# Attention scores on 50 contraction rows in two 64-row halves of the TensorE array

## The edit

The operands' four partial products (high and low part of q with high and low part of k, 64 rows, then 32 rows of zeros, then two rows for the maximum) become three: q high with k high, q low with k high, q high with k low, 48 rows, and the two rows of the maximum follow at once. This 50-row operand is laid out twice, at partition 0 and at partition 64. The keys are copied to both halves; the queries are split, the first 512 of the group to the lower half, the other 512 to the upper. The two matmuls of `scores` use one half each, and the units of the maximum alternate between the halves. All units of a slot are now issued between `scores` and `p_v`; before, one stood there and the rest behind `p_v`. A group's load is ten DMAs (before: six), the maximum's way back four (before: two).

```diff
-ZROW, MROW = 64, 96
-SROWS = MROW + 2
+KROWS = 3 * HD
+SROWS = KROWS + 2
+HALF = QC // 2
+ROWS = 64
...
     def operands(i):
         ks[i] = sb(f"ks{i}", [P, SK], F32R)
-        qs[i] = sb(f"qs{i}", [P, QC], F32R)
+        qs[i] = sb(f"qs{i}", [P, HALF], F32R)
...
+    def piece_of(step):
+
+        j, piece = divmod(step // 2, PIECES)
+        return j, piece, step % 2
...
     def load(sp, h, i):
...
-        for part in range(2):
-            sp.dma_start(ks[i][2 * HD * part:2 * HD * (part + 1), :].bitcast(F32),
-                         k.k_dram[part, bass.ds(HD * g, HD), :].partition_broadcast(2)
-                         ).then_inc(loaded[i], 16)
-            src = k.q_dram[part, bass.ds(REP * HD * g, REP * HD), :].rearrange("(h d) q -> d h q", h=REP)
-            for row in (HD * part, HD * (part + 2)):
-                sp.dma_start(qs[i][row:row + HD, :].bitcast(F32).rearrange("d (h q) -> d h q", h=REP),
-                             src).then_inc(loaded[i], 16)
+        if isinstance(h, int) and h == 0:
+            sp.wait_ge(fixed_rows, 2 * (i + 1))
+        for half in range(2):
+            at = ROWS * half
+            for row, part, n in ((0, 0, 2), (2 * HD, 1, 1)):
+                sp.dma_start(ks[i][at + row:at + row + n * HD, :].bitcast(F32),
+                             k.k_dram[part, bass.ds(HD * g, HD), :].partition_broadcast(n)
+                             ).then_inc(loaded[i], 16)
+            for row, part in ((0, 0), (HD, 1), (2 * HD, 0)):
+                src = k.q_dram[part, bass.ds(REP * HD * g + HALF // S * HD * half, HALF // S * HD), :]
+                sp.dma_start(qs[i][at + row:at + row + HD, :].bitcast(F32).rearrange("d (h q) -> d h q", q=S),
+                             src.rearrange("(h d) q -> d h q", d=HD)).then_inc(loaded[i], 16)
...
     def rows_step_pe
-        j, piece = divmod(step, PIECES)
-        pe.matmul(bank[:, 0:PIECE], qs[i % FOUR][0:MROW, P * j:P * (j + 1)],
-                  ks[i % FOUR][0:MROW, STARTS[piece]:STARTS[piece] + PIECE],
+        j, piece, half = piece_of(step)
+        rows = slice(ROWS * half, ROWS * half + KROWS)
+        pe.matmul(bank[:, 0:PIECE], qs[i % FOUR][rows, P * j:P * (j + 1)],
+                  ks[i % FOUR][rows, STARTS[piece]:STARTS[piece] + PIECE],
                   start=True, stop=True).then_inc(rows_ready, 1)
...
         def scores(h, i, t):
...
                 mm = pe.matmul(score_bank[s % 2][0:keys(t), 512 * half:512 * (half + 1)],
-                               ks[i % FOUR][0:SROWS, P * t:P * t + keys(t)],
-                               qs[i % FOUR][0:SROWS, 512 * half:512 * (half + 1)], start=True, stop=True)
+                               ks[i % FOUR][ROWS * half:ROWS * half + SROWS, P * t:P * t + keys(t)],
+                               qs[i % FOUR][ROWS * half:ROWS * half + SROWS, :], start=True, stop=True)
...
         def slot(h, i, t, last):
             scores(h, i, t)
             steps = row_steps(FOUR * h + i, i, t, last)
-            for g, ii, step in steps[:1]:
+            for g, ii, step in steps:
                 rows_step(g, ii, step, last and ii == FOUR - 1)
             p_v(h, *divmod(TILES * i + t - 1, TILES))
-            for g, ii, step in steps[1:]:
-                rows_step(g, ii, step, last and ii == FOUR - 1)
```

More of the change, by code:

```diff
@@ L63 @@
 AT_WT = AT_XN + 32 * KB
+AT_PROBS = AT_WORK + 44672
 AT_GATE = 181 * KB
@@ L586, in attend @@
     assert base[0] - k_base(nc) <= AT_EARLY_END
-    assert base[0] - k_base(nc) >= AT_RES
     operands(2)
-    assert base[0] - k_base(nc) >= AT_XN
+    assert base[0] - k_base(nc) <= AT_XN
+    base[0] = k_base(nc) + AT_XN
     operands(3)
+    base[0] = k_base(nc) + AT_PROBS
     vg = [sb(f"vg{i}", [P, TILES, 2 * HD], F32) for i in range(2)]
@@ L633, in attend @@
     TURNS = GROUPS // FOUR
+    LOADS = 16 * 10
     MOVES = 16 * (REP + 1)
-    FIXED = 3 * FOUR + 4
+    FIXED = 2 * FOUR + 4
     AHEAD = TILES + 6
@@ L720, in fix_rows @@
     def fix_rows(pool, i):
[L721 to L724, removed]
+        for low in (32, 96):
+            nc.gpsimd.memset(ks[i][low:low + 32, :].bitcast(F32), 1.0).then_inc(fixed_rows, 1)
+        pool.wait_ge(fixed_rows, 2 * (i + 1))
     def gpsimd(pool):
@@ L805, in put_max @@
             for n, src in enumerate((max_hi, max_lo)):
-                row = MROW + n
-                sp.dma_start(qs[i % FOUR][row:row + 1, :].bitcast(F32).rearrange("o (j q) -> o j q", j=NQ),
-                             src[i % 2][:].bitcast(F32)).then_inc(max_loaded[i % FOUR], 16)
+                for half in range(2):
+                    row = ROWS * half + KROWS + n
+                    sp.dma_start(qs[i % FOUR][row:row + 1, :].bitcast(F32).rearrange("o (j q) -> o j q", q=P),
+                                 src[i % 2][NQ // 2 * half:NQ // 2 * (half + 1), :].bitcast(F32)
+                                 ).then_inc(max_loaded[i % FOUR], 16)
         def put_pv(h, i):
@@ L888, in rows_step_pe @@
             return
-        if isinstance(g, int) and g < 2 and step == 0:
-            pe.wait_ge(fixed_rows, 3 * (g + 1))
         if step == 0:
-            pe.wait_ge(loaded[i % FOUR], 24 * (g - i % FOUR) + 96)
-        j, piece = divmod(step, PIECES)
-        pe.matmul(bank[:, 0:PIECE], qs[i % FOUR][0:MROW, P * j:P * (j + 1)],
-                  ks[i % FOUR][0:MROW, STARTS[piece]:STARTS[piece] + PIECE],
+            pe.wait_ge(loaded[i % FOUR], LOADS * (g // FOUR + 1) if isinstance(g, int)
+                       else LOADS // FOUR * (g - i % FOUR) + LOADS)
+        j, piece, half = piece_of(step)
+        rows = slice(ROWS * half, ROWS * half + KROWS)
+        pe.matmul(bank[:, 0:PIECE], qs[i % FOUR][rows, P * j:P * (j + 1)],
+                  ks[i % FOUR][rows, STARTS[piece]:STARTS[piece] + PIECE],
                   start=True, stop=True).then_inc(rows_ready, 1)
@@ L903, in scores @@
             if t == 0:
-                pe.wait_ge(max_loaded[i % FOUR], 32 * (h + i // FOUR + 1))
+                pe.wait_ge(max_loaded[i % FOUR], 64 * (h + i // FOUR + 1))
             s = TILES * i + t
@@ L1021, in rows_step_dve @@
             return
-        nc.vector.tensor_reduce(piece_max[i % 2][:, step:step + 1], bank[:, 0:PIECE], AX.X, ALU.max
+        j, piece, half = piece_of(step)
+        at = (NQ // 2 * half + j) * PIECES + piece
+        nc.vector.tensor_reduce(piece_max[i % 2][:, at:at + 1], bank[:, 0:PIECE], AX.X, ALU.max
                                 ).then_inc(rows_free, 1)
@@ L1077, in vector @@
             if i == 2:
-                dve.wait_ge(max_loaded[FOUR - 1], 32 * TURNS)
+                dve.wait_ge(max_loaded[FOUR - 1], 64 * TURNS)
             nc.vector.tensor_copy(parts[0][:], w[:]).then_inc(w_hi, 1)
```

## The program it belongs to

```python
x = x + xattn(layernorm(x), ctx, ctx, Wq, Wk, Wv, Wo)
#   scores = einsum('bhqd,bhkd->bhqk', q, k) * 16 ** -0.5 ; probs = softmax(scores) ; out = probs @ v
#   4 query heads share one key head: 4 batches x 8 key heads = 32 groups of 4 x 256 = 1024 queries
x = x + ffn(layernorm(x))   # 16 experts of 56, top 2 of a softmax over the gate's logits
```

## The kernel as it stood

| what | before |
|---|---|
| median of three runs | 1145.43 us |
| span of the profiled execution | 1120.1 us |
| TensorE matmuls busy | 1045.8 us (93%) |
| TensorE weight loads busy (they overlap the matmuls) | 667.8 us (60%) |
| VectorE busy | 748.7 us (67%) |
| ScalarE busy | 536.1 us (48%) |
| DMA, mean over the span | 58 GB/s |
| the chain of work that ended last | TensorE 86%, VectorE 5%, DMA 3% |

### One profiled run, no edit

The page is one execution under the profiler, slowest core; times in us unless marked ns, Lnnn a source line. Parts: engine busy times, 40 slices in busy tenths (PEclk is TensorE's granted clock), DMA queues, the critical chain, the costliest instruction groups (busy, mean ns, idle before and its releaser), DMA issues.

```text
span 1120.1 us, 21007 instructions
## 1 busy us (share of the span) xinstructions
PE 1045.8 (93%) x7136; PEld 667.8 (60%) x7136; DVE 748.7 (67%) x1474; ACT 536.1 (48%) x661; POOL 86.5 (8%) x144
## 2 busy tenths in 40 slices
PE   5999489499999999999999999999999999989998
PEld 4788377355545545555554554554555554879997
DVE  5544157378858878876887887887788886843433
ACT  2344132256646656654665665665566667221111
POOL 6300002200000100010010010000001010100000
PEclk8999779699969999996999999999899999989999
DMA  4665526201000110110110111011010102000001
GB/s 169 203 205 177 169 84 238 77 24 32 29 29 28 55 36 27 38 46 18 40 42 29 37 50 32 27 47 42 26 39 30 31 14 80 13 1 20 19 0 39
DMA packets 45625, 65.41 MB, mean 58 GB/s; under 512 B 9572, under 2 KB 27620, under 8 KB 45560
## 3 DMA queue, kind: packets, MB, share of 16 engines
q1 hardware_dynamic: 45560, 64.70, 18.2%
HBM read 49.20 MB, written 13.11 MB: 56 GB/s over the span
## 4 chain that ended last, share of the span: by engine, by line
PE 86%; DVE 5%; DMA 3%; issue 3%; SPq 1%; ACT 1%; DVEq 0%; ACTq 0%
PE psum L894 23%; PE psum L919 21%; PE psum L91 20%; PE psum L907 17%; DMA tok<-in_ctx_dram 2%; PE psum L319 2%; DVE piece_max L1022 2%; DVE tok L520 1%; DMA qs<-max_lo 1%; SPq L807 1%; PE psum L887 1%; SPq L798 0%; DVE stats L512 0%; DVE tokTlo L470 0%; PE psum L370 0%
## 5 line engine op out<-in xcount | busy, mean ns | idle before, releaser
L1022 DVE TENSOR_REDUCE piece_max<-psum 128x1 f32<-128x402 f32 x1024 | 554.6, 571 | 173.6 <-PE psum L894 160.8
L987 ACT ACTIVATE probs<-psum 128x1024 f32<-128x1024 f32 (+1 forms) x416 | 425.6, 1023 | 309.1 <-PE psum L907 309.1
L894 PE MATMUL psum<-ks,qs 96*128 96x402 f32 x1024 | 379.5, 400 | 13.5 <-DVE piece_max L1022 13.1
L894 PEld LDWEIGHTS psum<-ks,qs 96*128 96x128 f32 x1024 | 184.1, 194 | 199.6 <-DVE piece_max L1022 122.0
L907 PE MATMUL psum<-qs,ks 98*128 98x512 f32 (+1 forms) x832 | 270.8, 407 | 15.4 <-DMA qs<-max_lo 15.4
L919 PE MATMUL psum<-probs,vg 128*32 128x256 f32 (+1 forms) x3328 | 273.1, 401 | 0.8 <-ACT probs L987 0.5
L907 PEld LDWEIGHTS psum<-qs,ks 98*128 98x128 f32 (+1 forms) x832 | 156.7, 193 | 24.4 <-issue 22.9
L919 PEld LDWEIGHTS psum<-probs,vg 128*32 128x32 f32 (+1 forms) x3328 | 66.5, 109 | 135.6 <-issue 124.8
L470 DVE TENSOR_TENSOR tokTlo<-psum,tokThi 128x512 fp32r<-128x512 f32 (+1 forms) x60 | 38.2, 668 | 47.8 <-ACT tokThi L395 47.4
L740 POOL COPY vg<-v 128x192 f32 (+1 forms) x64 | 15.3, 269 | 652.7 <-PE psum L919 652.7
L1453 DVE SCALAR_TENSOR_TENSOR gated<-tanh,psum 128x256 f32<-128x256 f32 x28 | 11.8, 421 | 72.1 <-ACT tanh L1427 72.1
(11 more groups left out here) (151 smaller groups left out, 743.8 us busy)
## 6 DMA issues: line engine op xcount, KB each, us to landing
ks<-k_parts SPq DMA_DIRECT2D x64, 200.1 KB
tok<-in_ctx_dram SPq DMA_DIRECT2D x12, 1024.0 KB, 5.5
qs<-q_parts SPq DMA_DIRECT2D x128, 64.0 KB
k_parts<-outhi SPq DMA_DIRECT2D x12, 256.0 KB, 2.2
k_parts<-outlo SPq DMA_DIRECT2D x12, 256.0 KB, 2.7
tok<-in_x_dram SPq DMA_DIRECT2D x2, 1024.0 KB, 5.4
q_parts<-outhi SPq DMA_DIRECT2D x8, 256.0 KB, 2.6
q_parts<-outlo SPq DMA_DIRECT2D x8, 256.0 KB, 2.8
```

The costliest lines, as they stand in the source:

```text
L894: pe.matmul(bank[:, 0:PIECE], qs[i % FOUR][0:MROW, P * j:P * (j + 1)], ks[i % FOUR][0:MROW, STARTS[piece]:STARTS[piece] + PIECE], start=Tr ...
L987: nc.scalar.activation(probs[s % FOUR][0:keys(t), :], score_bank[s % 2][0:keys(t), :], ACT.Exp, scale=HD ** -0.5).then_inc(probs_ready, 1)
L1022: nc.vector.tensor_reduce(piece_max[i % 2][:, step:step + 1], bank[:, 0:PIECE], AX.X, ALU.max).then_inc(rows_free, 1)
```

## Measured

The kernel with the change took 1340.13 us, the median of four runs (1337.44 to 1350.87), against 1142.49 us before (four runs): a ratio of 1.178, 95% interval 1.169 to 1.186. It became slower by 198 us, where faster by 87 us was forecast.

A forecast was written before the change was run, and what follows sets the result against it. The prediction took TensorE as the attention stage's limit before the change and VectorE after it. A saving of 416 x (1.68 - 1.45), about 95 us, less a little for low-clock spells, gave 1058 us, between 1008 and 1118.

The forecast's parts named there:

- The gain at full clock: Attention stage: score matmuls and neighbouring units use different array rows; a slot falls from 1.68 to about 1.45 us.
- The sum that gave 1058 us: Whole kernel: 416 x (1.68 - 1.45), about 95 us saved, less a little for low-clock spells.
- a little: Taken off the saving of about 95 us for spells at the low clock; the prediction gave it no number.
- the slower side: Attention stage: TensorE waits for VectorE and its clock falls to 0.50; slower by over 1% had chance 0.07.
- The 1165 us: Kernel time if the 0.50 clock level, brought on by TensorE waiting for VectorE, holds over half the attention stage.
- the saving of 95: Attention stage: 416 slots x (1.68 - 1.45) us, about 95 us, before the allowance for low-clock spells.
- The extra DMAs: Group loads: claimed off the path, as loads have more than a group's time; no cost was given.

## Looking back

### Why the prediction was wrong

**The cause.** The change is slower by 198 us because TensorE's granted clock stays at 0.50 (1.2 GHz) in nearly the whole attention stage, where it stood mostly at 1.00 (2.4 GHz) before; the mean over the profiled execution fell from 0.951 to 0.627. What keeps it there is the small number of rows that the score and maximum matmuls use, 48 and 50 instead of 96 and 98. Two runs show it, the second by rows of zeros alone. With the 50-row operand alone, in one half and in the old order, the kernel took 1625.73 us at a mean clock of 0.599 (one run), although its matmuls followed each other at the pace at which the old kernel's do while that one is at the low clock. And with 14 rows of zeros added to the queries in each half of the change, so that the matmuls name 62 and 64 rows, the kernel took 1061.75 us at 0.922 (four runs), 0.9325 of the time before; columns, order and number of DMAs were the change's.

**The gain at full clock was forecast about rightly.** The forecast was that a slot (128 keys, 416 in all) would fall from 1.68 us to 1.45, TensorE being quicker through the halves and VectorE the limit, with 1.26 us of reductions per slot. In the one spell at full clock, from 917 to 940 us, a slot took 1.39 us, and the two score matmuls 0.50 instead of 0.63; with the halves filled a slot at full clock takes 1.39 us as well. VectorE was busy for 14.5 of the 16 us from 920 to 936, about 1.26 us per slot, but TensorE's records were full too, so which of the two was the limit is not shown. 416 slots x 0.29 us would be 121 us; the filled halves gained about 78 over the kernel before, as they too lose some time in spells at the low clock (a mean of 0.89 to 0.95 in the stage) and in waits. The Trainium skill says of tiles in different row groups that they run at the same time ("TensorE: Matmul & The Clock Gate", Part 3: Packing small matmuls — row/col tiling), and that one matmul on 32 rows alone takes as long as one on 128 (the same page, Why this matters for your kernels). The trace agrees: the two score matmuls in two halves took 0.50 instead of 0.63 us, and at the low clock two on 50 rows in one half took 1.05 us, as two on 98 rows did.

**The step that failed is the clock.** The sum that gave 1058 us took the whole stage at full clock and put the spells at the low clock at "a little", some 8 us. The prediction had the right danger and the wrong trigger and size: it let the clock fall only through waiting, "shorter slots leave TensorE waiting for VectorE", gave the slower side a chance of 0.07, and put it at 1165 us for half of the stage. But TensorE did not wait: from 260 to 860 us its records are busy for 600 of 600 us, at a clock of 0.50. And it was not half of the stage but nearly all of it, with slots of 2.24 us instead of the 1.45 forecast; 416 x (2.24 - 1.68) would be 233 us, of which 198 came about, since the old kernel too has spells at the low clock and the change one at the full. The 1165 us, for which the prediction shows no working, were too few as well: half of the slots at 2.24 instead of 1.45 us are 164 us, which takes its 1050 us (1145 less the saving of 95) to about 1214.

**What happens at a fall.** The old kernel also drops to 0.50 after a wait (at about 504 us, after TensorE was busy for 8.19 of 10 us) and is back at 1.00 by 530 us. The change enters the stage at 0.50 and stays there for some 690 us. It comes back once, from about 917 to 940 us, and falls again after a wait (2.87 of 4 us busy). So the difference lies less in the falling than in the coming back; both kernels begin the attention stage with a fall (0.50 at 210 to 220 us before, at 228 to 232 in the change). The Trainium skill explains the clock by how busy TensorE has been and advises keeping it busy without gaps to hold the full clock ("TensorE: Matmul & The Clock Gate", Part 1: The HAM clock gate). The trace differs: TensorE was busy without a gap for 600 us and the clock stayed at 0.50; here the measurement decides.

**The order and the halves are not the main cause.** With the old order put back the kernel still took 1287.36 us at a clock of 0.66. The 50-row operand in one half, without the halves at work together, took the 1625.73 us named above. With 62 and 64 rows in one half only it took 1617.66 us at 0.605; the same rows in two halves that work together have 0.922. So two halves help the clock, if each is filled.

**What stays open.** An added full-row matmul per slot made the kernel slower (1490.52 us), as it lengthened each slot by about 0.7 us; its clock stood at 0.50 to 930 us and then at 1.00 for some 230 us, and whether the added work brought that about is open. With the old order the clock was at full for some 86 us, in the change for 23; that is one run, and may be chance. Whether the scores' rows or the units' rows matter more, and whether in the halves it is the number of rows or the filling of each half, was not separated. Nor was the three-product operand run in one half with zeros up to 96 and 98 rows, so there the rows are not separated from the fourth product; in the halves, zeros alone made the difference.

**The extra DMAs** were put off the path in the forecast, as the loads have more than a group's time. For the loads that holds: the units' matmuls, which wait for them, wait 2.5 us in all in the change, 2.3 of them for VectorE. The maximum's way back, four DMAs instead of two, is another matter. In the change the score matmuls wait only 4.0 us for it, in slots of 2.24 us. With the halves filled, at a mean clock of 0.922, they wait 28.8 us, 12.5 of them at once; before it was a single wait of 15.4:

```profile
L923 PE MATMUL psum<-qs,ks 64*128 64x512 f32 (+1 forms) x832 | 219.4, 523 | 28.8 <-DMA qs<-max_lo 28.8
```

So the maximum's way back came onto the path where the clock held; whether through the two DMAs more or through the shorter slots was not tried.

### What to carry to other kernels

When a change makes matmuls use fewer rows, look for what it does to the granted clock before adding up what it saves: a TensorE that is busy in every slice can be at half its clock, and the row of busy time will not show it. Cutting zeros or spare products out of an operand is not free of risk; here rows of zeros in each half were worth 278 us. Judge a packing of the array by a stretch at full clock and by how the kernel comes back from a fall, as two separate things.

### What the runs showed of the hardware that was not expected

- Two kernels with matmuls of the same columns at the same distances, all of them at 0.50, part ways by their rows and what these hold: with 96 and 98 rows the clock returned to 1.00, with 48 and 50 it stayed at 0.50 for the whole stage (1625.73 us against 1141.95).
- Rows in which one operand is zero still make a difference to the clock: 14 such rows in each of two halves raised the mean clock from 0.627 to 0.922. In one half alone they did not (0.599 and 0.605).
- Two 512-column matmuls in two halves end within 0.50 us at full clock, against 0.63 one after the other.
